# Expert weights spread over partitions by selector products on TensorE, in an eight-core attention and mixture-of-experts kernel

**Trace summary.** The page is one execution under the profiler, slowest core; times in us unless marked ns, Lnnn a source line. Parts: engine busy times, 40 slices in busy tenths (PEclk is TensorE's granted clock), DMA queues, the critical chain, the costliest instruction groups (busy, mean ns, idle before and its releaser), DMA issues.

```text
span 100.7 us, 1688 instructions; the slowest of 8 cores (96.9 to 100.7 us)
## 1 busy us (share of the span) xinstructions
PE 83.7 (83%) x570; PEld 71.0 (70%) x570; DVE 73.8 (73%) x208; ACT 61.4 (61%) x104; POOL 45.0 (45%) x53
## 2 busy tenths in 40 slices
PE   3989996997786899799999779998999309998940
PEld 3968894576544677499674478997999309997930
DVE  4324573796977999999999747789995047879951
ACT  0428341279989988999999945475565123354610
POOL 5204302000089999398900000848898056557300
PEclk9999999999999655556999999999999965599995
DMA  1789999995000000000000000000025970000001
GB/s 47 142 270 215 342 362 326 333 346 222 18 0 0 0 0 0 3 7 0 0 0 0 0 7 0 0 0 0 0 52 122 166 229 17 0 3 0 0 0 52
DMA packets 3638, 8.26 MB, mean 82 GB/s; under 512 B 669, under 2 KB 1933, under 8 KB 3246
## 3 DMA queue, kind: packets, MB, share of 16 engines
q1 hardware_dynamic: 3198, 7.62, 25.3%
q10 hardware_dynamic: 432, 0.54, 2.5%
HBM read 8.02 MB, written 0.14 MB: 81 GB/s over the span
## 4 chain that ended last, share of the span: by engine, by line
PE 35%; ACT 23%; DVE 20%; POOL 9%; issue 7%; DMA 3%; DVEq 0%; POOLq 0%; ACTq 0%
DVE sb_w L745 8%; POOL sb_moe_low L397 6%; ACT sb_w L537 6%; PE bank L904 6%; ACT sb_w L543 5%; PE bank L1103 4%; PE bank L1105 4%; PE bank L1104 4%; PE bank L961 4%; DVE sb_h_low L872 3%; DMA sb_x<-x 3%; PE bank L1149 2%; DVE sb_h L864 2%; PE bank L907 2%; ACT sb_moe_high L555 1%
## 5 line engine op out<-in xcount | busy, mean ns | idle before, releaser
L397 POOL TENSOR_TENSOR sb_moe_low<-sb_moe_raw,sb_moe_high 128x256 fp32r<-128x256 f32 (+4 forms) x17 | 21.3, 1284 | 14.4 <-DVE sb_moe_high L705 12.1
L904 PE MATMUL bank<-sb_idle_high 128*128 128x256 f32 x138 | 23.9, 332 | 2.4 <-DVE sb_idle_high L595 1.6
L904 PEld LDWEIGHTS bank<-sb_idle_high 128*128 128x128 f32 x138 | 21.6, 235 | 3.5 <-DVE sb_idle_high L595 1.6
L573 ACT ACTIVATE sb_silu<-bank 128x256 f32<-128x256 f32 (+1 forms) x23 | 8.8, 382 | 12.7 <-PE bank L1105 10.8
L864 DVE TENSOR_TENSOR sb_h<-bank,sb_silu 128x256 f32<-128x256 f32 (+1 forms) x23 | 9.4, 414 | 5.6 <-POOL sb_silu L425 4.9
L1103 PE MATMUL bank<-sb_x_high,sb_moe_high 128*128 128x256 f32 (+1 forms) x44 | 13.2, 301 | 0.0
L1104 PE MATMUL bank<-sb_x_low,sb_moe_high 128*128 128x256 f32 (+1 forms) x44 | 13.1, 297 | 0.0
L1105 PE MATMUL bank<-sb_x_high,sb_moe_low 128*128 128x256 f32 (+1 forms) x44 | 13.0, 296 | 0.0
L872 DVE TENSOR_TENSOR sb_h_low<-sb_h,sb_h_high 128x256 fp32r<-128x256 f32 (+1 forms) x19 | 11.2, 590 | 2.1 <-ACT sb_h_high L581 2.0
L581 ACT ACTIVATE sb_h_high<-sb_h 128x256 fp32r<-128x256 f32 (+1 forms) x19 | 7.8, 410 | 4.8 <-DVE sb_h L864 4.7
L1103 PE MATMUL bank<-sb_h_high,sb_moe_high 128*128 128x256 f32 (+1 forms) x19 | 6.3, 330 | 4.3 <-DVE sb_h_low L872 4.3
(11 more groups left out here) (214 smaller groups left out, 177.0 us busy)
## 6 DMA issues: line engine op xcount, KB each, us to landing
sb_moe_raw<-w_moe SPq DMA_DIRECT2D x2, 1088.0 KB, 11.7
sb_moe_raw<-w_moe SPq DMA_DIRECT2D x1, 1152.0 KB, 16.1
sb_share<-shares SPq DMA_DIRECT2D x4, 256.0 KB, 7.9
sb_moe_raw<-w_moe SPq DMA_DIRECT2D x1, 960.0 KB, 17.9
sb_w_exp<-w_exp SPq DMA_DIRECT2D x1, 512.0 KB, 9.5
sb_share_mixed<-shares SPq DMA_DIRECT2D x1, 288.0 KB, 6.8
sb_rows<-rows ACTq DMA_DIRECT2D x1, 264.0 KB, 7.2
sb_sel_norms_raw<-sel_norms SPq DMA_DIRECT2D x1, 260.0 KB
```

What stands on the lines that cost most here:

```text
L397: return pool.tensor_tensor(moe_low[:, lanes], moe_raw[:, lanes], moe_high[:, lanes].bitcast(F32), ALU.subtract)
L573: nc.scalar.activation(silu[u % RING][0:n, :], gu_banks[u % 4][0:n, 0:SEQ], ACT.Silu).then_inc(s["silu"], 1)
L904: mm(bank[at][:, 0:SEQ], idle_high[:, 0:P], idle_high[:], start=True, stop=True)
```

**Starting point.**

- time, median of 3 runs (lowest to highest): 103.16 us (102.69 to 103.81)
- the profiled execution: its time, its span: 102.44 us, 100.7 us on core 4, the slowest
- spans of cores 0 to 7: 96.9, 99.3, 99.9, 98.7, 100.7, 99.5, 99.4, 99.6 us
- mean granted TensorE clock of cores 0 to 7: 0.924, 0.921, 0.904, 0.926, 0.887, 0.931, 0.921, 0.931
- busy share on core 4: PE 83%, DVE 73%, ACT 61%, POOL 45%
- `sel_norms` copy on ScalarE, 65x1024: 1.04 us
- two copies of a 128x512 bank to `slots` on ScalarE: 1.08 us together
- `values` memset on GpSimd, 128x1024: 0.95 us, at 10.08 us
- `xn` made by VectorE, `kg` begins: from 5.26 us for 0.60 us; 8.88 us
- issue of the DMA for `w_out` to its landing: 7.2 us, issued at 6.78 us

**Task.**

```python
def _moe_forward(x, Wg, W1, W2, W3):           # x 256x128, E = 8, top 2, hidden 352
    scores = jax.nn.softmax(xt @ Wg.T, axis=-1)
    w, idx = jax.lax.top_k(scores, TOPK)
    w = w / (w.sum(axis=-1, keepdims=True) + 1e-20)
    cw = jnp.zeros((T, E), xt.dtype).at[jnp.arange(T)[:, None], idx].add(w)
    h = jax.nn.silu(jnp.einsum('td,ehd->teh', xt, W1)) * jnp.einsum('td,ehd->teh', xt, W3)
    out = jnp.einsum('teh,edh->ted', h, W2)
    y = jnp.einsum('te,ted->td', cw, out)
# then x = layernorm(x + y)
```

**Patch.** The routing weights no longer go through DRAM. VectorE splits `cw` (tokens on partitions, 8 experts) into high and low parts, TensorE transposes both, two tiles of 16 rows, and VectorE copies them to `cwT` (rows 0 to 15 of a tile whose other rows are zero). Behind the gate and up products of units 8 to 13 TensorE multiplies `cwT` by selectors, 128x128 each, which hold a 1 where a partition takes a row of an expert: 11 products of 256 columns, two to a bank, and ScalarE copies each pair (512 columns) to SBUF right behind silu of the same unit. The selectors come in by one more DMA (16 rows of 1408 values) ahead of the expert weights; GpSimd clears their tile and `cwT` behind `xn` (and now clears `values` there too), and ScalarE copies the 16 rows into it behind its half of `x1T`. Banks 6 and 7 hold the spread pairs, so the down accumulators of experts 0 and 1 share bank 4, those of experts 2 and 3 bank 5; their weighting is moved from units 13, 15, 17, 18 to 12, 13, 16, 17. Some tiles move to the part of SBUF that is reused.

```diff
+SHARE_ORDER = [(4, 4), (4, 7), (5, 5), (5, 7), (6, 6), (6, 7), (7, 7), (0, 0), (1, 1), (2, 2), (3, 3)]
+SHARES = len(SHARE_ORDER)
+SHARE_PAIRS = -(-SHARES // 2)
...
-        cw_by_expert, cwT = sb("cw_by_expert", [P, E, TILES]), sb("cwT", [E * TILES, P])
-        shares_dram = nc.dram_tensor("shares", [E, TILES, P], F32).ap()
+        cw, cw_parts, cwT = sb("cw", [P, TILES, E]), sb("cw_parts", [P, TILES, 2, E], F32R), sb("cwT", [P, SEQ], F32R)
+        sel_share_raw, sel_share = sb("sel_share_raw", [2 * E, SHARES, P]), sb("sel_share", [P, SHARES, P], F32R)
...
-        WEIGH = (13, 15, 17, 18)
+        SPREAD = ROUTE + 2
+        WEIGH = (12, 13, 16, 17)
...
-            return down_banks[e if e < HALF else 0][:, 0:SEQ]
+            if e >= HALF:
+                return bank[4][:, 0:SEQ]
+            return bank[4 + e // 2][:, e % 2 * SEQ:(e % 2 + 1) * SEQ]
...
+            load(sel_share_raw[:], "sel_share", "in_share")
             for i in range(4):
...
-            sp.wait_ge(s["cwT"], 1)
-            sp.dma_start(shares_dram.rearrange("e t p -> (e t) p"), cwT[:]).then_inc(s["shares"], 16)
-            sp.wait_ge(s["shares"], 16)
...
-            spread_shares(share[:, 4:6, :], slice(4, 6), "share2")
-            spread_shares(share[:, 0:2, :], slice(0, 2), "share0")
...
             rstd_of(pool, 0).then_inc(s["rstd0"], 1)
+            pool.wait_ge(s["xn"], TILES)
+            pool.memset(values[:], 1.0).then_inc(s["set"], 1)
+            pool.memset(cwT[:].bitcast(F32), 0.0).then_inc(s["spread_set"], 1)
+            pool.memset(sel_share[:].bitcast(F32), 0.0).then_inc(s["spread_set"], 1)
             pool.wait_ge(s["in_rows"], 16)
...
             for u in BY_POOL:
-                if u % NCH == 0:
-                    pool.wait_ge(s[f"share{u // NCH // 2}"], 16)
-                if u == FIRST + NCH - 1:
-                    pool.wait_ge(s["mixed"], 2 * 16)
+                pool.wait_ge(s["share"], share_index(u) // 2 + 1)
                 pool.wait_ge(s["silu"], u + 1)
...
             nc.scalar.activation(x1T[:, 0:P], turned[0][:, 0:P], ACT.Copy).then_inc(s["x1T"], 1)
+            act.wait_ge(s["spread_set"], 2)
+            act.wait_ge(s["in_share"], 16)
+            nc.scalar.activation(sel_share[0:2 * E], sel_share_raw[:], ACT.Copy).then_inc(s["spread_rows"], 1)
...
+                if SPREAD < u <= SPREAD + SHARE_PAIRS:
+                    i = u - SPREAD - 1
+                    act.wait_ge(s["share_p"], i + 1)
+                    pair = share[:, 2 * i:min(2 * i + 2, SHARES), :].rearrange("p e n -> p (e n)")
+                    nc.scalar.activation(pair, share_banks[i % 2][:, 0:pair.shape[1]], ACT.Copy).then_inc(s["share"], 1)
                 if CAST <= u < SPLIT + CAST:
...
-                nc.vector.tensor_tensor(cw_by_expert[:].rearrange("p e t -> p t e"), r["picked"][:],
-                                        spread(r["inverse"][:], E), ALU.mult).then_inc(s["cw1"], 1)
+                nc.vector.tensor_tensor(cw[:], r["picked"][:], spread(r["inverse"][:], E), ALU.mult).then_inc(s["cw_high"], 1)
+                dve.wait_ge(s["cw_high"], 1)
+                nc.vector.tensor_copy(cw_parts[:, :, 0, :], cw[:]).then_inc(s["cw_high"], 1)
+                dve.wait_ge(s["cw_high"], 2)
+                nc.vector.tensor_tensor(cw_parts[:, :, 1, :], cw[:], cw_parts[:, :, 0, :].bitcast(F32), ALU.subtract
+                                        ).then_inc(s["cw1"], 1)
...
                     dve.wait_ge(s["cwT_p"], 1)
-                    nc.vector.tensor_copy(cwT[:], cwT_bank[0:E * TILES, 0:P]).then_inc(s["cwT"], 1)
+                    dve.wait_ge(s["spread_set"], 2)
+                    nc.vector.tensor_copy(cwT[0:2 * E, :], cwT_bank[0:2 * E, 0:SEQ]).then_inc(s["cwT"], 1)
...
-                    if e % 2 == 0:
-                        dve.wait_ge(s[f"share{e // 2}"], 16)
-                    dve.wait_ge(s["down_p"], (e + 1) * NCH)
+                    dve.wait_ge(s["share"], SHARE_ORDER.index((e, e)) // 2 + 1)
+                    dve.wait_ge(s["down_p"], (e // 2 + 1) * 2 * NCH)
...
+                if SPREAD < u <= SPREAD + SHARE_PAIRS:
+                    i = u - SPREAD - 1
+                    pe.wait_ge(s["cwT"], 1)
+                    pe.wait_ge(s["spread_rows"], 1)
+                    if i >= 2:
+                        pe.wait_ge(s["share"], i - 1)
+                    for j in range(2 * i, min(2 * i + 2, SHARES)):
+                        last = mm(share_banks[i % 2][:, j % 2 * SEQ:(j % 2 + 1) * SEQ], sel_share[:, j, :], cwT[:],
+                                  start=True, stop=True)
+                    last.then_inc(s["share_p"], 1)
```

More of the change, by code:

```diff
@@ L97, in build @@
             w product inverse halves w_pool avT_p avT av_p rden1 o0 o oT_p oT out_p xb1 stats4 std4 rstd4 x3
-            x3T_p x_high x_low x3T logits1_p logits1 chain1 shifted1 exp1 picked1 cw1 cwT_p cwT shares share0 share1
-            share2 share3 mixed w_high_act w_high_dve w_low w_dve weighed sums gu_p silu h h_high h_low down_p wy y
+            x3T_p x_high x_low x3T logits1_p logits1 chain1 shifted1 exp1 picked1 cw_high cw1 cwT_p cwT in_share
+            spread_set spread_rows share_p share w_high_act w_high_dve w_low w_dve weighed sums gu_p silu h h_high h_low down_p wy y
             r4_p stats5 std5 rstd5 stored result""".split()
@@ L113, in build @@
             at += n
-        w_qkvg, w_proj, w_router = sb("w_qkvg", [P, 4 * D]), sb("w_proj", [P, D]), sb("w_router", [P, 2, E])
+        w_router = sb("w_router", [P, 2, E])
         w_qk, w_vg, w_out = sb("w_qk", [P, 2 * D]), sb("w_vg", [P, 2 * D]), sb("w_out", [P, D])
         sel_lanes, sel_norms = sb("sel_lanes", [P, 2, 2, P], F32R), sb("sel_norms", [2 * NORMS + 1, 2 * GROUPS, P], F32R)
-        sel_lanes_raw, sel_norms_raw = sb("sel_lanes_raw", [P, 2, 2, P]), sb("sel_norms_raw", [2 * NORMS + 1, 2 * GROUPS, P])
         sum_lanes = sb("sum_lanes", [P, 2, 2 * NORMS])
@@ L148, in build @@
                  for layer in range(2)]
-        cw_by_expert, cwT = sb("cw_by_expert", [P, E, TILES]), sb("cwT", [E * TILES, P])
-        shares_dram = nc.dram_tensor("shares", [E, TILES, P], F32).ap()
+        cw, cw_parts, cwT = sb("cw", [P, TILES, E]), sb("cw_parts", [P, TILES, 2, E], F32R), sb("cwT", [P, SEQ], F32R)
+        sel_share_raw, sel_share = sb("sel_share_raw", [2 * E, SHARES, P]), sb("sel_share", [P, SHARES, P], F32R)
         with ExitStack() as phase:
             early = lambda name, shape: phase.enter_context(nc.sbuf_tensor("sb_" + name, shape, F32))
+            sel_lanes_raw, sel_norms_raw = early("sel_lanes_raw", [P, 2, 2, P]), early("sel_norms_raw", [2 * NORMS + 1, 2 * GROUPS, P])
+            w_qkvg, w_proj = early("w_qkvg", [P, 4 * D]), early("w_proj", [P, D])
             xn, xnT = early("xn", [P, TILES, D]), early("xnT", [P, SEQ])
@@ L167, in build @@
             inverse0 = phase.enter_context(nc.sbuf_tensor("sb_inverse0", [P, 2, TILES * SEQ], F32))
-        share, share_mixed = sb("share", [P, E, SEQ]), sb("share_mixed", [P, HALF - 1, SEQ])
+        share = sb("share", [P, SHARES, SEQ])
         RING = 6
         ROUTE = 5
-        WEIGH = (13, 15, 17, 18)
+        SPREAD = ROUTE + 2
+        WEIGH = (12, 13, 16, 17)
         ADD_DVE, ADD_POOL = {15: 0, 17: 1, 19: 2}, {21: 3}
@@ L194, in build @@
         oT_banks, out_banks, x3T_banks = bank[3:5], bank[5:7], bank[1:3]
-        gu_banks, down_banks, cwT_bank, last_banks = bank[0:4], bank[4:8], bank[7], bank[6:8]
+        gu_banks, cwT_bank, share_banks, last_banks = bank[0:4], bank[7], bank[6:8], bank[6:8]
         r3, r4 = ([b[:, 0:D] for b in banks] for banks in (out_banks, last_banks))
@@ L291, in share_of, with share_index @@
         def share_of(u):
+            return share[:, share_index(u), :]
+        def share_index(u):
             k, ch = divmod(u - FIRST, NCH)
-            return share_mixed[:, k, :] if ch == NCH - 1 else share[:, HALF + k, :]
+            return SHARE_ORDER.index((HALF + k, E - 1 if ch == NCH - 1 else HALF + k))
         def add(engine, e):
@@ L329, in _ @@
                 sp.dma_start(moe_raw[:, lanes], dram["w_moe"][:, lanes]).then_inc(s[f"in_moe{i}"], 16)
-            sp.wait_ge(s["cwT"], 1)
-            sp.dma_start(shares_dram.rearrange("e t p -> (e t) p"), cwT[:]).then_inc(s["shares"], 16)
-            sp.wait_ge(s["shares"], 16)
-            def spread_shares(to, experts, sem):
-                sp.dma_start(to, shares_dram[experts].rearrange("e t p -> e (t p)").unsqueeze(0).to_broadcast(to.shape)
-                             ).then_inc(s[sem], 16)
-            spread_shares(share[:, 4:6, :], slice(4, 6), "share2")
-            spread_shares(share[:, 0:2, :], slice(0, 2), "share0")
[L343 to L347, removed]
             for t in range(TILES):
@@ L373, in _ @@
             pool.memset(euler[:], math.e).then_inc(s["set"], 1)
-            pool.memset(values[:], 1.0).then_inc(s["set"], 1)
             pool.wait_ge(s["var1"], 1)
@@ L857, in _ @@
```

(27 more changed lines are left out.)

**Predicted.** The last layer was taken as bound by TensorE until unit 15, then by the DRAM round trip, with VectorE's remaining work setting the end. 103.2 less about 3.3 gave 99.8 us, range 98.4 to 101.8.

**Outcome.** Run time went down by 1.2%.

Over 20 executions of each kernel the changed one took 101.97 us in the median (99.78 to 106.36), the one before 102.47 us (101.4 to 103.83): a ratio of 0.9875, 95% interval 0.9831 to 0.9919, so 1.25% faster where 3.3% was forecast. The profiled execution took 102.52 us.

A forecast was written before the change was run, and what follows sets the result against it.

The forecast's parts named there:

- the DMA wait: Last layer: the routing weights' round trip through DRAM ends last; GpSimd waits 3.5 us for the share tile; removed.
- when weighting begins: Last layer, GpSimd: low parts done at 77.6, weighting begins near 78.3 instead of 81.1, 2.8 us earlier.
- that the clock loss would go: Last layer, TensorE after its stall: clock granted at 0.51, a loss of up to 2.6 us that should go.
- from cores to the time: End of kernel: all cores come to 97 to 98 us instead of 99 to 101, time 103.2 to 99.8 us.
- the 97 to 98 us of an undisturbed core: End of kernel: VectorE's work stays, so cores come to about core 0's span, which ended at 96.9 us.
- TensorE's stall of 3.8 us: Last layer: TensorE needs h of unit 12 for its next banks and stands still for 3.8 us.
- the starting point: Whole kernel: the time of the kernel before, from which the gain was subtracted, 103.2 us.
- the early layer paid nothing: Early layers: the selector copy, about 1.35 us, fits into ScalarE's 1.73 us of idle time.
- units 8 to 13 did slow: Last layer: added products and copies slow each of these units by about 0.25 us.

**Why the prediction was wrong, and where the gain went.**

The change sends the routing weights through TensorE and ScalarE and no longer through DRAM. The forecast was 99.8 us from 103.16; measured were 101.97 against 102.47 us over 20 executions each, with a ratio of 0.9875 (0.9831 to 0.9919), 1.25% faster. An undisturbed core here is one that keeps its full clock in the last layer and was not slow in the first.

**The main cause of the gain** is the DMA wait that is gone. With the round trip kept but issued early enough (carrying other data), the kernel before took 99.25 us, ratio 0.965 (0.9549 to 0.9751), and its last layer, from the start of `x_high` (its first work on VectorE) to the start of `sums` (the last sum), took 28.4 us where it took 31.7 in the median of the eight cores. So 3.3 us were to be had on the typical core. The changed kernel takes 30.0 us for that stretch on an undisturbed core: it keeps 1.7 of the 3.3 us and gives 1.6 back. **The main cause of the miss** is that few executions have eight undisturbed cores. When all eight were, the time was 99.41 us, near the forecast; the median of 101.97 us is 2.6 more. In the profiled execution, of 102.52 us, the slowest core had lost 1.85 us in the first layer and 1.5 us in the last, both with TensorE at half speed for a stretch.

**First step that failed: when weighting begins.** GpSimd's weighting of silu was put at 78.3 us, with GpSimd's low parts (its work before it) done at 77.6 and 0.25 us more for each of six units. On an undisturbed core it began at 79.6, and the low parts were done only then. The added products were counted, with their length, but not the chain that feeds them. In the kernel before TensorE waited 0.5 us for the routing weights; in the changed one it waits 1.1 us for them and 0.7 us more for their transposed copy. VectorE's timeline of core 4 has the reason:

```profile
69.50 0.73 DVE L848 TENSOR_TENSOR sb_cw<-sb_route_picked,sb_route_inverse 128x16 f32<-128x16 f32 x1
70.27 0.38 DVE L850 CAST sb_cw_parts<-sb_cw 128x16 fp32r<-128x16 f32 x1
70.68 0.17 DVE L852 TENSOR_TENSOR sb_cw_parts<-sb_cw,sb_cw_parts 128x16 fp32r<-128x16 f32 x1
...
71.10 0.41 DVE L884 TENSOR_TENSOR sb_h_low<-sb_h,sb_h_high 128x256 fp32r<-128x256 f32 x1
...
71.77 0.85 DVE L884 TENSOR_TENSOR sb_h_low<-sb_h,sb_h_high 96x256 fp32r<-96x256 f32 x1
72.54 0.41 DVE L865 CAST sb_cwT<-bank 16x256 fp32r<-16x256 f32 x1
```

The split into two parts adds 0.6 us of dependent work on 16 columns, and the copy to `cwT` stands in VectorE's order behind two `h` and two `h_low`, of which the last took 0.85 us. The one before it took 0.41, with GpSimd idle; beside the second GpSimd was making low parts from 71.60. In all eight traces `h_low` took 0.41 to 0.43 us with GpSimd idle and up to 1.02 with GpSimd busy, while `h`, which reads one input from a TensorE bank, took 0.40 to 0.43 in either case. The Trainium skill, page "SBUF — State Buffer", section "Who interferes with whom", says that a VectorE instruction with two inputs in SBUF contends with a GpSimd instruction that reads SBUF; the trace agrees with it here, 0.85 against 0.41 us.

These waits and the nine added products ahead of unit 12 (1.1 us at 0.12 each) moved silu of unit 12 from 13.8 to 16.4 us behind the start of `x_high`. In the kernel before silu had been ready 1.0 to 1.4 us before GpSimd was, which hid part of that. But each of the low parts of units 15 to 22 waits for an `h_low`, so the low parts slowed with the units too, and GpSimd makes the last of them (78.92 to 79.66 us on core 4) before it weights, although silu of unit 12 was done at 78.90. That order cost up to 0.7 us; no run changed it. With the whole chain of the routing weights moved one unit later the wait of 1.1 us was gone, weighting began 0.5 us earlier, and the ratio was 0.9696 (0.9626 to 0.9767) where the changed kernel had 0.9769 (0.9649 to 0.9889) in the same comparison; the intervals overlap, so it is the trace that shows the 0.4 to 0.5 us, not the time. The rest of the 1.6 us given back, some 1.2 us, was not taken apart: the 12 added products of TensorE come to 1.4 us at 0.12 each, but no run took these out, so their part is worked out, not shown.

**Second step that failed: that the clock loss would go.** The 3.8 us stall with its clock of 0.51 behind it did go. The two new gaps, 1.1 and 0.7 us, with 1.4 us of products between them, brought another: between 72 and 76 us the clock was granted at 0.69 on core 2, which is half speed (1.2 GHz of 2.4) for part of the window, and that core ran 19 products where core 4 ran 29. It cost 1.5 us from `x_high` to weighting (19.06 against 17.52), and nothing of it was made good later. Three of sixteen cores lost it in two profiled executions of the changed kernel. Making the first gap 2.2 us long made it five of eight; filling both gaps with idle products made it none of sixteen. The spans of all executions go the same way (cores with a mean clock under 0.85 left out): a span of 98.6 us or more was seen on 66 of 202 cores of the changed kernel, on 23 of 36 with the wider gap and on 13 of 90 with the gaps filled. The gaps are therefore the cause of this loss; why one core loses its clock and its neighbour with the same gap does not, stays open. That filling them shortens the time is not shown: timed beside the changed kernel it took 100.72 us against 101.09, and the ranges overlap. The Trainium skill, page "TensorE: Matmul & The Clock Gate", section "A second HAM failure mode: psum-queue depth-cycling", reports a kernel in which frequent short idle times between groups of products made the clock swing between its two levels; the trace agrees in kind, with two short gaps and one fall to half clock behind them.

**Third step that failed: from cores to the time.** The forecast said that all cores would come to 97 to 98 us. An undisturbed core does (97.2 to 97.9 us, and in an execution where all eight were undisturbed the time was 99.41 us). But such an execution is the exception: in 2 of 26 of the changed kernel no core took 98.6 us or more. Besides the clock lost in the last layer there is a second disturbance, which the change did not bring: on 8 of the 64 cores profiled, `kg` (made in the first layer) comes at 10.3 us or later where it comes at 8.4 to 9.5 elsewhere, and at `x_high` the core is 1.1 to 2.1 us behind the median of the others. On all eight of them, and on no other, TensorE was still at half speed at 8 us: a pair of its products took 1.05 us instead of 0.6 to 0.8. A late input `x` alone does not do it, as other cores with `x` as late had full speed and `kg` by 9.5 us. It was seen in the kernel before with early transfers (three cores), in the changed kernel (core 1, which lost clock in the last layer as well and took 100.8 us), with the wider gap (one core) and with the gaps filled, where it alone put three cores at 98.8 to 99.1 us (97.0 to 97.4 on the others). Why the clock rises late on these cores stays open.

The forecast took the slowest core, which had lost the most clock of the eight, as the measure of the gain: 100.7 to 97.5. From the median of the cores, 99.45 to 97.7 in the two profiled executions, the gain is 1.8 us, and the slowest of eight gains less than that: the wait for the first tile of weights had held up seven of the eight cores (by 1.3 to 3.5 us), while now one core in three is slow, and nearly every execution still has one.

**What came out right by luck:** the 97 to 98 us of an undisturbed core. It was taken from core 0 of the kernel before, which ended at 96.9 us, on the ground that its weights were there in time and that VectorE's work set its end. But only the first tile of weights was. Weighting of unit 14 needs a second tile, `share_mixed`, and GpSimd stood idle before it; the lines are core 0 and core 3 of the kernel before, then core 2 of that kernel with early transfers:

```profile
80.97 0.73 POOL L425 TENSOR_TENSOR sb_silu<-sb_silu,sb_share_mixed 128x256 f32<-128x256 f32 x1 [2.11 <-ACT sb_silu L573]
...
82.80 0.73 POOL L425 TENSOR_TENSOR sb_silu<-sb_silu,sb_share_mixed 128x256 f32<-128x256 f32 x1 [2.23 <-DMA sb_share_mixed<-shares]
...
78.85 0.91 POOL L425 TENSOR_TENSOR sb_silu<-sb_silu,sb_share_mixed 128x256 f32<-128x256 f32 x1
```

On core 0 the profile names ScalarE's silu, but silu of unit 14 had been done at 78.28 us, and the only other thing this step waits for is the DMA. Without these waits the last layer took 28.4 us, 1.2 less than core 0's 29.63. So core 0 was no floor: what the changed kernel gains over it by having no DMA wait, it gives back in the steps above, and its 30.0 us lies beside 29.63 by chance. A smaller reading was off without harm: TensorE's stall of 3.8 us ended with `h_low` of unit 11, which VectorE makes behind `h` of unit 12, and not with a free bank.

**A smaller part** lay in the starting point: 103.16 us was the median of three executions, over 20 the kernel before took 102.47.

**Steps that held:** the early layer paid nothing (the selector copy took 1.36 us of ScalarE's idle time, the exponentials began 0.05 us later); units 8 to 13 did slow from 1.07 to 1.30 us each, with TensorE busy in all of 76 to 80 us.

**What to carry to other kernels.**

When work moves from a DMA to the engines, cost the chain that feeds it and not only the work: small dependent steps in the order of a busy engine turn into waits of the next engine (1.8 us here, where 0.5 had been). Ask of each new gap of TensorE what the clock does behind it; if the gap can't be closed, idle products in it may be free, as the 9 and 5 of them were here (30.0 us from `x_high` to `sums` with and without them). Before a core is taken as the floor of what can be reached, look whether it too waits for what the change removes. And for a time that is the slowest of eight cores, forecast from the typical core and then add what one core in eight will suffer.

**What was not expected of the hardware.**

Two gaps of 1.1 and 0.7 us were enough for half clock on some cores (0.69 granted from 72 to 76 us) and not on others with the same gaps (1.00), at 1.5 us a core. In the first layer TensorE can stay at half speed until 10 or 11 us on some cores while it reaches full speed by 5 to 8 us on the others, in either kernel (`kg` at 10.4 against 8.9 us in one execution). The clock's rows read 1.00 there in both cases; it is the length of the products, 1.05 against 0.6 us a pair, that shows it.
